# Three output products in 256-column halves, with the row mean as a 257th column, in a two-layer Perceiver kernel

## The diff under test

- The weights `e_wo` (both attentions) and `w_proj` get a 513th column for each chunk: minus the mean of its row over the 512 columns. The arrays carry a zero there. For attention 0, ACT's two Sign instructions over `e_wo` become two each, with a read-out of the sums; for attention 1, ACT sums the rows in four extra steps inside the experts' loop (pairs 8 to 11); for `w_proj`, in four extra steps after norm 4. A small ACT instruction then writes the column. `x` gets a 513th column as well, minus its own mean; DVE writes it after norms 1 and 3, and the product's own column gives it at norms 2, 4 and 5.
- Each of the three products is run as columns 256 to 512 with the mean (257 columns, bank `ln_bank`) and then columns 0 to 255 (bank `ln_bank_b`). For the attentions all four chunks of the first half come first; in retention the halves alternate for chunks 0 and 1. The transposes of the first centred half are put between chunks 1 and 2 of the second half (attention), or after its last chunk and ahead of the residual (retention). Those of the second half are put between chunks of the next product. The next products take their chunks in the order 2, 3, 0, 1.
- DVE's `centre_halves` copies the mean from PSUM, centres the first half, takes its statistics, and does the same for the second half; variance comes last. Both transposes' copies and the copies of the two halves to `x` are ACT's (`xT_copies_and_residual`).
- At norm 2, DVE selects the experts ahead of its share of `x_part`, POOL scales its rows ahead of `half_rstd`, and four `keep_clock` matmuls stand before the router's second half. The 12 `keep_clock` matmuls of the three norms go, and so do their three behind the transposes.
- Regions move by four columns in `ra`.

The diff, cut to its core:

```diff
-        ln_bank = [None, 4, 2, 7, 2, 1]
+        ln_bank = [None, 4, 2, 7, 2, 7]
+        ln_bank_b = [None, None, 3, None, 3, 2]
...
+                    if i == 2:
+                        pool.wait_ge(xn_ready, 5)
+                        pool.tensor_scalar(x_scaled, xn[:, 256:512], rstd, None, ALU.mult)
...
+                if m == 3:
+                    for c in (k - 3, k - 2):
+                        ins = act.activation(e_wo[:, c, 0:D], e_wo[:, c, 0:D], ACT.Sign, accum_out=wo_sum[:, c:c + 1])
+                else:
+                    ins = act.activation(part, part, ACT.Sign)
+                ins.then_inc(quant_done, 1)
...
+            act.wait_ge(quant_done, 12)
+            act.activation(e_wo[:, :, D], wo_sum, ACT.Copy, scale=-1.0 / D).then_inc(quant_done, 1)
+
+            def xT_copies_and_residual(i):
                 act.wait_ge(xT_ps, 2 * i)
-                act.activation(xnT[:, 0:2, :].rearrange("p c t -> p (c t)"), ps[:, 5, 0:256], ACT.Copy).then_inc(xTa_ready, 1)
+                act.activation(xnT[:, 2:4, :].rearrange("p c t -> p (c t)"), ps[:, 5, 0:256], ACT.Copy).then_inc(xTa_ready, 1)
+                act.wait_ge(xT_ps, 2 * i + 1)
+                act.activation(xnT[:, 0:2, :].rearrange("p c t -> p (c t)"), ps[:, 6, 0:256], ACT.Copy).then_inc(xT_ready, 1)
+                act.wait_ge(var_ready, i + 1)
+                act.activation(x[:, 256:D + 1], ps[:, ln_bank[i], 0:257], ACT.Copy)
+                act.activation(x[:, 0:256], ps[:, ln_bank_b[i], 0:256], ACT.Copy).then_inc(res_done, 1)
                 if i == 2:
                     act.wait_ge(rstd_ready, 4)
                     act.wait_ge(xn_ready, 5)
                     act.activation(x_part[0], xn[:, :], ACT.Copy, scale=rstd).then_inc(x_part_done, 1)
...
+                if 8 <= p < 8 + C:
+                    if p == 8:
+                        act.wait_ge(ld_e1, 16)
+                        act.wait_ge(placed_w_done, 3)
+                    act.wait_ge(quant_done, 13 + p - 8)
+                    act.activation(row_junk, e_wo[:, p - 8, 0:D], ACT.Copy, accum_out=wo_sum[:, p - 8:p - 7]).then_inc(quant_done, 1)
             moe_hT_copy_queued(PAIRS - 1)
+            act.wait_ge(quant_done, 13 + C)
+            act.activation(e_wo[:, :, D], wo_sum, ACT.Copy, scale=-1.0 / D).then_inc(quant_done, 1)
...
+            for c in range(C):
+                act.wait_ge(quant_done, 14 + C + c)
+                act.activation(ret_junk, w_proj[:, c, 0:D], ACT.Copy, accum_out=wo_sum[:, c:c + 1]).then_inc(quant_done, 1)
+            act.wait_ge(quant_done, 14 + 2 * C)
+            act.activation(w_proj[:, :, D], wo_sum, ACT.Copy, scale=-1.0 / D).then_inc(quant_done, 1)
...
+                dve.tensor_scalar(x[:, D:D + 1], mv[:, 0:1], -1.0, None, ALU.mult)
+
+            def centre_halves(i, halves_done):
+                first, second = ps[:, ln_bank[i], :], ps[:, ln_bank_b[i], 0:256]
+                dve.wait_ge(halves_done, 1)
+                link(dve.tensor_copy(neg_mean, first[:, 256:257]))
+                dve.tensor_scalar(xn[:, 256:D], first[:, 0:256], neg_mean, None, ALU.add).then_inc(xn_ready, 1)
+                dve.bn_stats(stats2[:, 0, :], first[:, 0:256])
+                dve.wait_ge(halves_done, 2)
+                dve.tensor_scalar(xn[:, 0:256], second, neg_mean, None, ALU.add).then_inc(xn_ready, 1)
+                link(dve.bn_stats(stats2[:, 1, :], second))
+                dve.bn_aggr(mv, stats2).then_inc(var_ready, 1)
...
-            centre(2)
+            centre_halves(2, ap_ps[0])
+            dve.wait_ge(r_ps, 1)
+            link(dve.max(top8, ps[:, 0, 0:E0]))
+            link(dve.match_replace(r_rep, top8, ps[:, 0, 0:E0], -3e38))
+            dve.tensor_tensor(r_sel, ps[:, 0, 0:E0], r_rep, ALU.not_equal).then_inc(sel_done, 1)
             dve.wait_ge(rstd_ready, 4)
             dve.wait_ge(x_part_done, 1)
             dve.scalar_tensor_tensor(xn[:, 0:256], xn[:, 0:256], rstd, x_part[0][:, 0:256], ALU.mult,
                                      ALU.subtract).then_inc(places_done, 1)
-            dve.wait_ge(r_ps, 1)
-            link(dve.max(top8, ps[:, 0, 0:E0]))
-            link(dve.match_replace(r_rep, top8, ps[:, 0, 0:E0], -3e38))
-            dve.tensor_tensor(r_sel, ps[:, 0, 0:E0], r_rep, ALU.not_equal).then_inc(sel_done, 1)
...
+            def first_transposes(i):
+                pe.wait_ge(xn_ready, 2 * i)
+                for c in (2, 3):
+                    ins = pe.transpose(ps[:, 5, (c - 2) * P:(c - 1) * P], xn[:, c * P:(c + 1) * P], ident)
+                ins.then_inc(xT_ps, 1)
+
+            def second_transposes(i):
+                pe.wait_ge(xn_ready, 2 * i + 1)
+                for c in (0, 1):
+                    ins = pe.transpose(ps[:, 6, c * P:(c + 1) * P], xn[:, c * P:(c + 1) * P], ident)
+                ins.then_inc(xT_ps, 1)
+
+            def residual(bank, i):
                 pe.wait_ge(res_done, i)
-                pe.matmul(ps[:, bank, :], ident, x[:, :], start=first, stop=False)
+                pe.matmul(ps[:, bank, :], ident, x[:, 0:D], start=True, stop=False)
+
+            def first_residual(i, k):
+                pe.wait_ge(res_done, k)
+                pe.matmul(ps[:, ln_bank[i], 0:257], ident, x[:, 256:D + 1], start=True, stop=False)
+
+            def second_residual(i, last):
+                return pe.matmul(ps[:, ln_bank_b[i], 0:256], ident, x[:, 0:256], start=not last, stop=last)
+
+            def first_columns(i, w, src, c, last=False):
+                return pe.matmul(ps[:, ln_bank[i], 0:257], src[:, c, :], w[:, c, 256:D + 1], start=False, stop=last)
+
+            def second_columns(i, w, src, c, first=False, last=False):
+                return pe.matmul(ps[:, ln_bank_b[i], 0:256], src[:, c, :], w[:, c, 0:256], start=first, stop=last)
...
-                residual(2, ln, True)
+                nxt = ln + 1
+                first_residual(nxt, ln)
+                second_residual(nxt, False)
                 pe.wait_ge(at2_sb[a], 3 if a == 0 else 2)
-                for c in range(C):
-                    if c == 2:
-                        pe.wait_ge(aoT_sb[a], 1)
-                    ins = pe.matmul(ps[:, 2, :], att_oT[a][:, c, :], e_wo[:, c, :], start=False, stop=(c == C - 1))
-                ins.then_inc(ap_ps[a], 1)
+                pe.wait_ge(quant_done, 13 if a == 0 else 14 + C)
+                first_columns(nxt, e_wo, att_oT[a], 0)
+                first_columns(nxt, e_wo, att_oT[a], 1)
+                pe.wait_ge(aoT_sb[a], 1)
+                first_columns(nxt, e_wo, att_oT[a], 2)
+                first_columns(nxt, e_wo, att_oT[a], 3, last=True).then_inc(ap_ps[a], 1)
+                second_columns(nxt, e_wo, att_oT[a], 0)
+                second_columns(nxt, e_wo, att_oT[a], 1)
+                first_transposes(nxt)
+                second_columns(nxt, e_wo, att_oT[a], 2)
+                second_columns(nxt, e_wo, att_oT[a], 3, last=True).then_inc(ap_ps[a], 1)
+                pe.wait_ge(xTa_ready, nxt)
 
             attention(0)
 
 
-            x_transposes(2)
             pe.wait_ge(ld_gw, 16)
-            for c in range(C):
-                if c == 2:
+            for c in (2, 3, 0, 1):
+                if c == 0:
+                    second_transposes(2)
+                    keep_clock(4, 1)
...
-            x_transposes(4)
             pe.wait_ge(ld_b1, 16)
             def projection(t):
                 if t == 2:
                     pe.wait_ge(res_done, 4)
-                for c in range(C):
-                    if t == 0 and c == 2:
+                for c in (2, 3, 0, 1):
+                    if t == 0 and c == 3:
+                        second_transposes(4)
+                    if t == 0 and c == 0:
                         pe.wait_ge(xT_ready, 5)
-                    ins = pe.matmul(ps[:, t, :], xnT[:, c, :], w_ret[:, c, t, :], start=(c == 0), stop=(c == C - 1))
+                    ins = pe.matmul(ps[:, t, :], xnT[:, c, :], w_ret[:, c, t, :], start=(c == 2), stop=(c == 1))
...
-            residual(1, 4, True)
-            keep_clock(3, 2)
+            first_residual(5, 4)
+            keep_clock(3, 1)
...
+            pe.wait_ge(quant_done, 15 + 2 * C)
+            first_columns(5, w_proj, ret_oT, 0)
+            second_columns(5, w_proj, ret_oT, 0, first=True)
+            gated_transposes(1)
+            first_columns(5, w_proj, ret_oT, 1)
+            second_columns(5, w_proj, ret_oT, 1)
+            pe.wait_ge(ret_oT_sb, 1)
+            first_columns(5, w_proj, ret_oT, 2)
+            first_columns(5, w_proj, ret_oT, 3, last=True).then_inc(proj_ps, 1)
+            second_columns(5, w_proj, ret_oT, 2)
+            second_columns(5, w_proj, ret_oT, 3)
+            first_transposes(5)
+            second_residual(5, True).then_inc(proj_ps, 1)
...
+            router_product(2)
+            router_product(3)
+            f1_first_gate(2)
+            second_transposes(5)
+            f1_first_gate(3)
+            pe.wait_ge(xT_ready, 6)
```

(61 more changed lines are left out.)

73 lines of the change are left out of this document (40 added, 33 removed).

## The program it belongs to

```python
x = x + _L0_xattn_ref(_layernorm(x), ctx_512, ...)   # latent cross attention, 16 heads, 1024 context rows
x = x + _L0_attn_ref(_layernorm(x), ...)             # 32 heads of 16, weights replaced by sign * mean |w|, causal
x = x + _L0_ffn_ref(_layernorm(x), ...)              # 32 experts, the 8 best of each token, inner size 192
x = x + _L1_xattn_ref(_layernorm(x), ctx_512, ...)   # attention to the context, 16 heads of 32
x = x + _L1_attn_ref(_layernorm(x), ...)             # retention: rotated q and k, decay, group norm, gate, projection
x = x + _L1_ffn_ref(_layernorm(x), ...)              # router over 128, 8 basis functions, shared FFN

def _layernorm(x, eps=1e-5):
    return (x - mean(x)) / sqrt(var(x) + eps)        # over the 512 features
```

## Where the time went without the edit

| | us |
|---|---|
| median of 3 runs | 348.8 |
| lowest, highest | 348.14, 348.85 |
| time of the profiled execution | 350.06 |
| its span | 348.3 |
| PE busy (of it matmuls of constants, `keep_clock`) | 337.1 (20.2) |
| DVE, ACT, POOL busy | 153.7, 97.3, 37.0 |

### One profiled run, no edit

One profiled execution on the slowest core, in us unless ns is written; L12 is line 12 of the kernel. 1 busy time (PEld: TensorE's weight loads), 2 busy tenths in 40 slices (PEclk: granted clock), 3 DMA queues, 4 the chain that ended last, 5 costly groups with the idle time before them and its releaser, 6 DMA issues.

```text
span 348.3 us, 5398 instructions
## 1 busy us (share of the span) xinstructions
PE 337.1 (97%) x2206; PEld 218.9 (63%) x2208; DVE 153.7 (44%) x332; ACT 97.3 (28%) x198; POOL 37.0 (11%) x76
## 2 busy tenths in 40 slices
PE   8989999999999999999999999999999999999997
PEld 6878889999988565655443433434366556544455
DVE  2039677777772135654212212321276255653221
ACT  1101224666665002323222221312113135210110
POOL 1003000000000020041000000000048400102110
PEclk9999999999999999999999999999999999999999
DMA  7999989950002500025798999999999920000000
GB/s 247 425 424 449 425 338 438 423 235 2 0 2 84 219 0 2 2 64 238 281 410 360 370 422 359 366 389 421 405 356 425 428 80 1 2 0 0 0 0 32
DMA packets 7944, 79.43 MB, mean 228 GB/s; under 512 B 1008, under 2 KB 1904, under 8 KB 3056
## 3 DMA queue, kind: packets, MB, share of 16 engines
q1 hardware_dynamic: 7920, 79.09, 55.8%
HBM read 78.82 MB, written 0.26 MB: 227 GB/s over the span
## 4 chain that ended last, share of the span: by engine, by line
PE 86%; DMA 6%; DVE 4%; SPq 2%; issue 1%; ACT 0%
PE ps L1489 12%; PE ps L1662 10%; PE ps L1229 8%; PE ps L1203 8%; DMA ra<-in_wq 6%; PE ps L1517 5%; PE ps L1536 4%; PE ps L1307 4%; PE ps L1472 3%; PE ps L1586 3%; PE ps L1528 2%; PE ps L1358 2%; PE ps L1450 2%; PE ps L1378 1%; PE ps L1683 1%; PE ps L1500 1%
## 5 line engine op out<-in xcount | busy, mean ns | idle before, releaser
L1489 PE MATMUL ps<-rd,ra 128*64 128x384 f32 x256 | 44.4, 489 | 0.1
L1203 PE MATMUL ps<-rd 128*128 128x128 f32 x256 | 35.9, 276 | 0.1
L1489 PEld LDWEIGHTS ps<-rd,ra 128*64 128x64 f32 x256 | 18.0, 137 | 26.5 <-issue 25.6
L1203 PEld LDWEIGHTS ps<-rd 128*128 128x128 f32 x256 | 32.8, 195 | 0.4 <-DVE rd L739 0.2
L947 DVE SCALAR_TENSOR_TENSOR ra<-ra,ps 128x192 f32<-128x192 f32 x16 | 5.7, 354 | 59.3 <-ACT ra L610 59.3
L1229 PE MATMUL ps<-rd,ra 128*128 128x129 f32 x256 | 31.2, 274 | 0.0
L1229 PEld LDWEIGHTS ps<-rd,ra 128*128 128x128 f32 x256 | 29.8, 191 | 0.0
L1662 PE MATMUL ps<-rd,xnT 128*128 128x512 f32 x64 | 28.0, 593 | 0.0
L610 ACT ACTIVATE ra<-ps 128x192 f32<-128x192 f32 x16 | 5.3, 331 | 65.9 <-PE ps L1489 65.9
L767 DVE TENSOR_REDUCE xn<-ps 128x128 f32<-128x512 f32 x32 | 21.7, 682 | 0.7 <-PE ps L1203 0.7
L1096 PE MATMUL ps<-ones 128*128 128x256 bf16 x139 | 20.2, 289 | 1.0 <-POOL ones L399 1.0
(11 more groups left out here) (270 smaller groups left out, 494.5 us busy)
## 6 DMA issues: line engine op xcount, KB each, us to landing
rd<-in_ring SPq DMA_DIRECT2D x8, 2560.0 KB, 8.8
rd<-in_ring SPq DMA_DIRECT2D x8, 2048.0 KB, 8.4
rd<-in_f1gu SPq DMA_DIRECT2D x8, 1024.0 KB, 13.6
rb<-in_wb SPq DMA_DIRECT2D x1, 5120.0 KB, 32.2
ra<-in_e SPq DMA_DIRECT2D x2, 2560.0 KB, 14.1
rb<-in_b SPq DMA_DIRECT2D x1, 5120.0 KB, 21.6
ra<-in_wr SPq DMA_DIRECT2D x4, 1152.0 KB, 19.1
ra<-in_wq SPq DMA_DIRECT2D x3, 1024.0 KB, 17.2
```

The costliest lines, as they stand in the source:

```text
L1203: ins = pe.matmul(ps[:, 2 * (u % 2) + j // 4, P * (j % 4):P * (j % 4) + P], kvT[:, u % 2, P * j:P * j + P], rows, start=True, stop=True)
L1489: ins = pe.matmul(ps[CAP * e:CAP * e + CAP, 2 + p % 2, 0:2 * I0].rearrange("p (g n) -> p g n", g=2), moe_xq[q % 2][:, c, CAP * e4:CAP * e4 ...
```

## Expected

TensorE is on 86% of the chain, partly as filler, so the waits at three layer-norm seams were targeted. Gains of 2.1 + 1.4 + 0.2 = 3.7 us off the 348.8 median gave 345.1, range 344.0 to 346.9.

## Timing with the edit

The kernel now needs 0.93% less time.

The changed kernel takes 345.38 us (median of 4 runs, 345.29 to 346.12) where the kernel before takes 348.81 (4 runs, 348.14 to 348.85): the ratio is 0.9907, with a 95% interval of 0.9891 to 0.9923. The forecast was 345.1, in a range of 344.0 to 346.9. The profiled execution of the changed kernel has a span of 343.6 and a time of 345.36.

A forecast was written before the change was run, and what follows sets the result against it.

The forecast's parts named there:

- part 1: Product cut in halves: two halves take 3.46 us like the uncut product, the 257-column width priced at nothing.
- Rival E: Slower: 257-column passes pay for odd width and start, 351.6 us at double length; chance 0.06.
- part 2: Seam from attention 1 into retention: 2.7 us ahead of the projection become 0.40 + 0.22, gain 2.1 us.
- The reciprocal deviation that was feared to come late: Attention 1 into retention: rstd later than centring, estimated 277.6, read only at 278.3, so hidden by 0.7 us.
- rival D: Statistics, now later, are awaited at each seam after all, so the early half doesn't free PE: 348.8 us; chance 0.04.
- part 3: Retention into the last FFN: 1.34 us behind the product instead of 2.7, 0.1 gained ahead; sum 1.46, taken as 1.4.
- The next thing late: Last FFN's router coefficients: come at 310.3, PE wants them at 310.4; the earlier slack of 1.9 us is gone.
- part 4: Attention 0 into the experts: POOL and ACT move with the later variance; gather gains 0.2 us, ends 0 and 0.85.
- the price of the collision: Before the experts' gather: place instruction meets POOL's first subtraction, one waits some 0.3 us, leaving a gain of 0.1.
- rival A: The forecast itself, 344.5 to 345.7 us; chance 0.58.
- Rival B: The experts' gather doesn't wait for POOL and ACT, and that seam gives 0.85: 344.4 us; chance 0.10.
- Rival C: New waits: first transposes stall 0.3 us more three times, coefficients come 0.5 late; gain 2.3, 346.5 us; chance 0.22.

The follow-up runs named there:

- coef_long: Changed kernel plus one 0.3 us instruction (a repeated comparison) in VectorE's chain from the last FFN's router to its coefficients: 346.35 us, ratio 0.9917.
- pool_short: Changed kernel without POOL's two small products (half_rstd and rstd2) at the norm ahead of the experts: 345.03 us, ratio 0.9879.
- exp_ahead: Changed kernel with ScalarE's expert exponentials put ahead of its copy of POOL's difference: 345.69 us, ratio 0.9912.

## Afterwards

### Why the prediction was right, and where it was not

**The halves (part 1)** were priced at nothing, and 1.90 for eight passes of 257 columns beside 1.89 says so. Rival E is gone: no pass is longer for its odd width.

**Attention 1 into retention (part 2)** was forecast at 2.1 and gave 2.09; undoing it alone gives it back. The steps hold one by one. On the clock of after, which is 1.52 earlier here (269.21 and 267.69 for the output transposes), the first transposes were forecast at 273.49 − 1.52 = 271.97 and came at 272.01; the projection at 274.68 − 1.52 = 273.16, and came at 273.15; the second transposes at 275.54 − 1.52 = 274.02, and came at 274.01. The reciprocal deviation that was feared to come late was ready at 275.4 and its square at 275.9; VectorE waits for both ahead of its first read, at 277.11: the slack is 1.2, more than the 0.7 forecast, and rival D with its stalled statistics did not arise.

**Retention into the last FFN (part 3)** was worked at 1.46 and taken at 1.4. Behind the gated transposes it gave 1.25 (forecast 2.7 − 1.34 = 1.36), ahead of them 0.18 (forecast 0.1): 1.43, but the 0.18 shows only where the delayed decay multiply doesn't swallow it. The next thing late was named rightly, with its slack: 0.1 forecast, 0.09 by coef_long.

**Attention 0 into the experts (part 4)** is the term that was mis-sized: 0.2 forecast, 0.04 at the gather, 0.02 at the first product. The mechanism was right: POOL's chain and the exponentials, not the places, release the gather, and the variance came 0.54 later (POOL's first step 6.06 after the output transposes in before, 6.60 in after; 0.55 forecast). What was too small was the price of the collision. The forecast had 0.3 without it and some 0.3 for it, which leaves nothing; it wrote 0.1 and took 0.2. The runs show the nothing: from POOL's first step to the end of its second row part it is 4.06 (150.76 to 154.82) where it was 3.77 (151.72 to 155.49), 0.29 more. The place instruction got its 0.42 and POOL's difference beside it 0.90, where POOL's like products take 0.66 (0.67 in the earlier trace rows), and one of POOL's small products beside VectorE's own row part took 0.32 where it takes 0.24 at other norms.

The Trainium skill (SBUF — State Buffer, "Who interferes with whom") gives the rule that the one of the two that comes second waits. The trace agrees in who waits: POOL, second by 0.05, took 0.24 longer, of an overlap of 0.37 (153.30 to 153.67). With POOL first, the place instruction ended 0.26 behind POOL's product in pool_short (153.65 and 153.39) and 0.28 behind it in the kernel before (156.40 and 156.12), whether it had started 0.29 or 0.37 ahead of that end. (POOL's two products of 0.75 in pool_short came second as well, each 0.2 before the end of a VectorE instruction.)

**What no step had** is the 0.35 in retention. The forecast took the stretch between the second and third seams as unchanged, because none of its work is changed. The trace of before has no row that shows such a delay, and what causes it, beyond its place in VectorE's stream, is open.

**The sum.** 2.09 + 1.43 + 0.02 − 0.35 = 3.19 against 3.7 forecast. The forecast time is the median of before less 3.7; the 1.3 by which the profiled execution lies above that median drops out of it. By the stretches the time would be 348.81 − 3.20 = 345.6, which is 0.5 above the forecast: 0.2 from the first seam and 0.35 from the delay. The timed medians give 0.3, and the 0.23 between is no stretch's gain; the start's scatter is the likely source, though the starts of the runs without a profile are not known. So it is partly luck that the time came as near as it did; rival A's place (344.5 to 345.7) holds it either way. Rival B is refuted by exp_ahead and pool_short, since the gather does wait for ScalarE and POOL. Rival C's stalls don't exist: no first transpose stands among PE's waits in the changed kernel, the largest wait ahead of a second one is 0.21 (150.08), and the coefficients came with 0.09 left.

### What to carry to other kernels

A mean that comes out of the product as one more column frees centring from the statistics, and then a product cut in halves hides the centring and transposes of one half behind the other: 2.1 and 1.4 us here, of gaps of 2.7, where one chain of engines set the gap, and next to nothing (0.04) where several did. In a web of engines find the engine whose own queue is full, POOL here, and take work off it; putting others ahead gave 0.01 at most, two small unread products less gave 0.50. When a stretch whose work did not change gets longer, compare stretches inside the trace over several variants, and try the number of instructions ahead on the engine that is late before looking for a cause in the data.

### What had not been expected of the hardware

A VectorE instruction started 0.35 us late in all eleven profiles with 275 VectorE instructions ahead of the scores, and on time with 271 (one profile) and 279 (two), whichever version of the work that was. The Trainium skill (Runtime: NRT & Kernel Launch, "Instruction fetch mechanics") says that an engine's sequencer fetches its instructions in blocks through a DMA queue of its own, and that crossing a block's end is mostly hidden. Four more instructions moved a transfer of that kind from 2.3 us behind the scores' start to 8.0 ahead of it, and the delay went with that; but the transfer stands behind the delayed start, not ahead of it, and the runs don't show that the one causes the other.

The neighbours' price was the other thing: with VectorE and POOL both reading operands from SBUF, the second of two instructions that overlap pays, and a small one pays most for its size. In the changed kernel a VectorE product of 32 columns, 0.16 behind the start of POOL's third row part, took 0.56 and ended 0.05 behind it (155.51 and 155.46):

```profile
154.79 0.67 POOL L439 TENSOR_TENSOR ra<-ra 128x256 bf16<-128x256 f32 x1
154.95 0.56 DVE L984 TENSOR_TENSOR sv<-sv 128x32 f32<-128x32 f32 x1 [1.27 <-ACT sv L622]
```

The same product in pool_short, where it started 0.02 ahead of POOL's:

```profile
154.13 0.19 DVE L985 TENSOR_TENSOR sv<-sv 128x32 f32<-128x32 f32 x1 [0.47 <-ACT sv L623]
```

So VectorE lost 0.37 here and 0.13 with the place instruction in pool_short (0.55 for 0.42), and POOL 0.24 (0.90 for 0.66). For a gather that hangs on both engines, it matters which of the two starts first.
